# The head's small product: tokens as weights, or the head as weights in four column strips and a transpose

## What was changed

The head becomes the weights (24 columns), and the moving side is 128 tokens per product; the four groups of tokens go into the four column strips, so that one 128x128 tile of PSUM holds the four results, 32 rows apart. ACT copies that tile to SBUF, over the first quarter of `bx_sb`, and PE transposes it into the second quarter of the same PSUM bank, tokens on the partitions again, where the routing reads it with a stride of 32 numbers in place of 24. On PE, `turn_strips` stands some products behind `multiply_head`; in batch 0 a weight product that stood ahead of `multiply_head` now stands behind it.

```diff
@@ -172,7 +172,10 @@
         h_ps = bx_ps[:, 0:P]
         heads_ps = tok_ps[:, 0:BATCH * SPREAD]
         head_ps = heads_ps.rearrange("p (b h) -> p b h", b=BATCH)
-        hold_ps = tok_ps[:, 0:SUB * HOLD].rearrange("p (s h) -> p s h", s=SUB)
+        strips_ps = tok_ps[:, 0:P]
+        turned_ps = tok_ps[:, P:2 * P]
+        hold_ps = turned_ps.rearrange("p (s h) -> p s h", s=SUB)
+        strips_sb = bx_sb[:, 0:P]
 
         ids_loaded = sem("ids_loaded")
         a_loaded = sem("a_loaded")
@@ -214,6 +217,8 @@
         bx_done = sem("bx_done")
         bx_ready = sem("bx_ready")
         hold_done = sem("hold_done")
+        strips_done = sem("strips_done")
+        strips_ready = sem("strips_ready")
         step = sem("step")
         shifted = sem("shifted")
         exp_ready = sem("exp_ready")
@@ -441,6 +446,11 @@
                     act.wait_ge(hold_done, b)
                 act.activation(bx_sb[:, :], bx_ps[:, :], ACT.Copy).then_inc(bx_ready, 1)
 
+            def copy_strips(b):
+
+                act.wait_ge(strips_done, b + 1)
+                act.activation(strips_sb, strips_ps, ACT.Copy).then_inc(strips_ready, 1)
+
             def exp(b):
                 act.wait_ge(shifted, b + 1)
                 act.activation(exp_sb[:, :, :], shift_sb[:, :, :], ACT.Exp).then_inc(exp_ready, 1)
@@ -456,35 +466,42 @@
             middle_g(1)
             copy_m(1, 0)
             copy_bx(0)
+            copy_strips(0)
             exp(0)
             high_g(2)
             copy_zt(0)
             middle_g(2)
             copy_bx(1)
             copy_m(2, 0)
+            copy_strips(1)
             exp(1)
             copy_zt(1)
             copy_bx(2)
+            copy_strips(2)
             exp(2)
             copy_zt(2)
             high_g(3)
             middle_g(3)
             copy_m(3, 0)
             copy_bx(3)
+            copy_strips(3)
             exp(3)
             copy_zt(3)
             copy_bx(4)
             copy_m(0, 1)
+            copy_strips(4)
             exp(4)
             copy_m(3, 1)
             copy_zt(4)
             copy_bx(5)
             copy_m(1, 1)
+            copy_strips(5)
             exp(5)
             copy_m(2, 1)
             copy_zt(5)
             for b in range(6, BATCH):
                 copy_bx(b)
+                copy_strips(b)
                 exp(b)
                 copy_zt(b)
             store_half(act, 1)
@@ -680,12 +697,21 @@
                 mm.then_inc(bx_done, 1)
 
             def multiply_head(b):
+
                 pe.wait_ge(bx_ready, b + 1)
                 if b > 0:
+                    pe.wait_ge(strips_ready, b)
+                tokens = bx_sb[:, :].rearrange("p (j t) -> p j t", j=STRIPS)
+                for j in range(STRIPS):
+                    mm = pe.matmul(strips_ps[QUAD * j:QUAD * j + HOLD, :], head_sb[:, place(b), :], tokens[:, j, :], start=True, stop=True)
+                mm.then_inc(strips_done, 1)
+
+            def turn_strips(b):
+
+                pe.wait_ge(strips_ready, b + 1)
+                if b > 0:
                     pe.wait_ge(z_ready, SUB * b)
-                for t in range(SUB):
-                    mm = pe.matmul(hold_ps[:, t, :], bx_sb[:, t * P:(t + 1) * P], head_sb[:, place(b), :], start=True, stop=True)
-                mm.then_inc(hold_done, 1)
+                pe.transpose(turned_ps, strips_sb, ident_sb[:, :]).then_inc(hold_done, 1)
 
             def turn_z(b):
                 for t in range(SUB):
@@ -743,9 +769,10 @@
             set_copied(0, 0)
             multiply_m(1, 0)
             multiply_b(0)
-            multiply_w(2, 2)
             pe.wait_ge(head_ready, 1 + ROUNDS)
             multiply_head(0)
+            multiply_w(2, 2)
+            turn_strips(0)
             multiply_w(2, 3)
             turn_z(0)
 
@@ -761,6 +788,7 @@
             multiply_m(2, 0)
             multiply_head(1)
             multiply_w(3, 1)
+            turn_strips(1)
             set_copied(2, 0)
             multiply_out(0, 8, 12)
             turn_z(1)
@@ -770,7 +798,9 @@
             multiply_b(2)
             multiply_out(1, 4, 5)
             multiply_head(2)
-            multiply_out(1, 5, 12)
+            multiply_out(1, 5, 7)
+            turn_strips(2)
+            multiply_out(1, 7, 12)
             turn_z(2)
             multiply_w(3, 3)
 
@@ -787,7 +817,9 @@
             multiply_b(3)
             multiply_out(2, 8, 9)
             multiply_head(3)
-            multiply_out(2, 9, 14)
+            multiply_out(2, 9, 10)
+            turn_strips(3)
+            multiply_out(2, 10, 14)
             turn_z(3)
             multiply_out(2, 14, 16)
 
@@ -800,6 +832,7 @@
                 multiply_head(b + 1)
                 set_copied(one, 1, 1)
                 multiply_out(b, 4, 6)
+                turn_strips(b + 1)
                 set_copied(one, 1)
                 multiply_m(other, 1)
                 multiply_out(b, 6, 8)
@@ -812,7 +845,9 @@
                 multiply_b(b + 1)
                 multiply_out(b, 4, 5)
                 multiply_head(b + 1)
-                multiply_out(b, 5, 13)
+                multiply_out(b, 5, 6)
+                turn_strips(b + 1)
+                multiply_out(b, 6, 13)
                 turn_z(b + 1)
                 multiply_out(b, 13, 16)
             multiply_out(BATCH - 1, 0, CH - 1)
```

## The computation

```python
Bx  = einsum('bni,bri->bnr', x, B[ids])          # 16 numbers per token
c   = einsum('bnr,bor->bno', Bx, A[ids])
result = einsum('bnd,od->bno', c, W_base) + b_base
logits = einsum('bnd,ed->bne', c, W_gate)        # 8 per token
probs  = softmax(logits)
top_p, top_i = top_k(probs, 2);  top_p /= sum(top_p)
route_w = sum(one_hot(top_i, 8) * top_p[..., None], axis=-2)
h   = einsum('bnd,erd->bner', c, A_ffn)
delta = einsum('bner,eor->bno', h * route_w[..., None], B_ffn)
out = x + result + delta
```

## Baseline

| what | value |
|---|---|
| time, median of 3 | 241.41 us (241.37 to 241.7) |
| the profiled execution's own time | 240.89 us |
| its span | 239.2 us |
| PE busy | 232.4 us (97%) |
| PE weight load (PEld) busy | 100.3 us (42%) |
| DVE busy | 126.9 us (53%) |
| ACT busy | 35.2 us (15%) |
| chain that ended last | PE 91%, DMA 5% |
| of it head product, L687 | 3% |
| of it turning z, L693 | 1% |
| head product, 64 instructions | 8.1 us busy, 264 ns mean |
| its weight loads, 64 of 128x128 | 8.1 us busy, 191 ns mean |
| granted TensorE clock | 1.0 of full speed |

### One profiled run, no edit

One profiled execution on the slowest core, in us unless ns is written; L12 is line 12 of the kernel. 1 busy time (PEld: TensorE's weight loads), 2 busy tenths in 40 slices (PEclk: granted clock), 3 DMA queues, 4 the chain that ended last, 5 costly groups with the idle time before them and its releaser, 6 DMA issues.

```text
span 239.2 us, 2957 instructions
## 1 busy us (share of the span) xinstructions
PE 232.4 (97%) x1135; PEld 100.3 (42%) x1135; DVE 126.9 (53%) x260; ACT 35.2 (15%) x68; POOL 23.3 (10%) x50
## 2 busy tenths in 40 slices
PE   7899999999999999999999999999999999999993
PEld 3334743434442443444343533343344254354441
DVE  0101320200755464394783980985298389579983
ACT  2110003131300400102300104300430000010000
POOL 2101010000002000100020030012001101101000
PEclk9999999999999999999999999999999999999999
DMA  5999999999999999999999999999979986824996
GB/s 198 309 409 418 413 417 421 422 418 419 418 419 423 423 420 422 423 423 425 355 387 427 426 419 427 385 390 322 340 301 374 333 349 264 349 93 197 394 373 263
DMA packets 16576, 88.57 MB, mean 370 GB/s; under 512 B 2290, under 2 KB 5490, under 8 KB 6578
## 3 DMA queue, kind: packets, MB, share of 16 engines
q1 hardware_dynamic: 10514, 58.00, 61.1%
q0 software_dynamic: 4160, 29.62, 29.9%
q10 hardware_dynamic: 1888, 0.75, 1.2%
HBM read 54.82 MB, written 33.55 MB: 369 GB/s over the span
## 4 chain that ended last, share of the span: by engine, by line
PE 91%; DMA 5%; SPq 1%; DVE 0%; issue 0%; DVEq 0%
PE out_ps L710 31%; PE g_ps L650 21%; PE g_ps L710 16%; PE bx_ps L679 12%; DMA m_sb<-WT 5%; PE out_ps L665 3%; PE tok_ps L687 3%; PE out_ps L660 2%; PE tok_ps L725 2%; PE bx_ps L693 1%; SPq L238 1%; PE g_ps L665 0%; DVE x_sb L598 0%; PE g_ps L660 0%; PE tok_ps L733 0%
## 5 line engine op out<-in xcount | busy, mean ns | idle before, releaser
L710 PE MATMUL out_ps<-zt_sb,m_sb 128*128 128x512 f32 x168 | 77.7, 597 | 0.0
L598 DVE SCALAR_TENSOR_TENSOR x_sb<-out_ps,bias_sb,x_sb 128x512 f32<-128x512 f32 x74 | 53.5, 748 | 15.3 <-PE out_ps L710 11.2
L650 PE MATMUL g_ps<-m_sb,a_sb 128*128 128x512 f32 x128 | 57.4, 597 | 1.1 <-DVE a_sb L246 0.9
L710 PEld LDWEIGHTS out_ps<-zt_sb,m_sb 128*128 128x128 f32 x168 | 31.0, 190 | 39.1 <-issue 35.5
L710 PE MATMUL g_ps<-zt_sb,m_sb 128*128 128x512 f32 x86 | 41.9, 599 | 0.0
L650 PEld LDWEIGHTS g_ps<-m_sb,a_sb 128*128 128x128 f32 x128 | 23.5, 190 | 30.0 <-issue 28.2
L598 DVE SCALAR_TENSOR_TENSOR x_sb<-g_ps,bias_sb,x_sb 128x512 f32<-128x512 f32 x37 | 27.2, 748 | 14.0 <-PE g_ps L710 12.2
L679 PE MATMUL bx_ps<-x_sb,b_sb 128*32 128x512 f32 x224 | 26.0, 595 | 0.0
L710 PEld LDWEIGHTS g_ps<-zt_sb,m_sb 128*128 128x128 f32 x86 | 15.7, 190 | 19.3 <-issue 17.6
L386 POOL DMA_DIRECT2D out<-x_sb x24 | 12.8, 534 | 99.7 <-DVE x_sb L598 99.7
L436 ACT ACTIVATE m_sb<-out_ps 128x512 f32<-128x512 f32 x28 | 14.5, 602 | 25.6 <-PE out_ps L665 25.6
(11 more groups left out here) (79 smaller groups left out, 102.4 us busy)
## 6 DMA issues: line engine op xcount, KB each, us to landing
x_sb<-xT SPq DMA_DIRECT2D x28, 1024.0 KB, 14.9
out<-x_sb POOLq DMA_DIRECT2D x24, 1024.0 KB, 9.4
m_sb<-WT SPq DMA_DIRECT2D x16, 1024.0 KB, 12.1
out<-x_sb SPq DMA_DIRECT2D x7, 512.0 KB, 3.0
m_sb<-xT SPq DMA_DIRECT2D x3, 1024.0 KB, 17.6
out<-m_sb POOLq DMA_DIRECT2D x3, 1024.0 KB, 9.4
m_sb<-EgT SPq DMA_DIRECT2D x1, 1088.0 KB, 11.1
be_sb<-BeT SPq DMA_DIRECT2D x1, 1024.0 KB, 13.0
```

The costliest lines, as they stand in the source:

```text
L598: dve.scalar_tensor_tensor(out=x, in0=out_bank[OUT_BANK[n]][:, :], scalar=bias_sb[:, c:c + 1], in1=x, op0=ALU.add, op1=ALU.add).then_inc(o ...
L650: mm = pe.matmul(g_ps[q % 2][:, :], a_sb[:, c, :, :].rearrange("p b r -> p (b r)"), w_ring[:, s, i, :], start=(c == 0), stop=(c == CH - 1))
L710: pe.matmul(out_bank[OUT_BANK[n]][:, :], m_sb[:, b // STRIPS, c // QC, b % STRIPS, (c % QC) * P:(c % QC + 1) * P], zt_sb[:, b % Z_SLOTS, : ...
```

## A guess before measuring

It took PE to bound the kernel (chain of waits 91% PE), summed 0.4 - 0.25 + 1.65 - 0.15 + 0.2 to about +1.8 us, and predicted 243.1 us, range 241.5 to 244.4, with chance 0.81 of slower.

## On the chip

Run time went up by 0.87%.

The changed kernel took 243.6 us (243.01 to 246.35, 5 runs) against 241.41 us: a ratio of 1.0087, 95% interval 1.0045 to 1.0129, so it is slower. In a second comparison it took 245.39 us (244.11 to 246.4, 4 runs) against 241.19 us: 1.0163, 1.0118 to 1.0209.

The account below looks back on a forecast made before the run.

Parts of the forecast that it names:

- PE has no slack: Batch 2, first output behind the routing: a bank frees at about 104.7 us, just when PE comes for it.
- batch 2's bank: Batch 2: the routing's result comes about 1.65 us later, so PE waits about 1.65 us, swallowing the batch's own gain.
- the term of batch 4, +0.1 us: Batch 4: the strips' copy queues on ACT behind four copies of 2.06 us, a net loss of 0.1 us.
- The price of strips and turning: PE, each batch: passes 0.2 us, entering and leaving strips 0.3, turning about 0.2; estimated 0.75 for 0.90 us, gaining 0.15.
- Batch 0: Head product follows its projection at once and waits for ACT's 0.60 us copy, hidden before by a weight product: net +0.4.
- Batch 1: The batch gains 0.25 us.
- Batch 3: The batch gains 0.15 us.
- Batch 5: As in batch 4, the strips' copy queues on ACT behind four copies of 2.06 us: net +0.1 us.
- Batches 6 and 7: The routing is delayed by one output product less, and these batches roughly break even.
- The sum of the forecast: Whole kernel: 0.4 - 0.25 + 1.65 - 0.15 + 0.2, given as about +1.8 us.

## Looking back

### Why the prediction was right in its verdict, and short in its sum

**The main cause.** The changed kernel is slower because its routing starts later, and that makes PE wait twice. In batch 2 PE waits 1.8 us for a PSUM bank that DVE frees only behind the routing (1.6 us net of the batch's own gain); in batch 4 it waits, through ACT's copies, for a store of batch 2's x that batch 3's late routing delays (in two traces batch 4 lost 1.2 and 1.4 us, of which 1.1 and 1.3 us go with the store). Together with small terms they make 2.9 and 3.1 us in these traces, counted from batch 0 to the end. With both removed, the bank by letting DVE finish two outputs ahead of the routing, the store by giving batch 3 its old product back, the rest of the new form left the end 0.12 us earlier than in the kernel before, by the same count, and the time at 241.55 against 241.21 us, where the changed kernel had taken 245.39 against 241.19 us. With the first removed alone, the time was already 241.93 us; the second wait's share is shown by the traces and not by the times.

**What was right: PE has no slack, and batch 2's bank decides.** The prediction read that the chain was 91% PE, that DVE came back from batch 2's routing at 103.94 us and freed the bank just when PE came for it, and that the new form would delay the routing by two outputs and a turning. It put the wait at 1.65 us; PE waited 1.77 us, 1.57 us net. With two lines moved on DVE and PE's program as it was, batch 2 went from a loss of 1.56 us to a gain of 0.47 us. In batch 2 alone, the new form cost the whole 1.56 us and took the kernel to 243.71 us against 241.19 us; the rest of that is, in its trace, 1.30 us in the first loads, which the change doesn't touch.

**What failed: the term of batch 4, +0.1 us.** The prediction saw there a queue on ACT (the strips' copy behind four copies of 2.06 us) and left it at that. It didn't ask what those four copies wait for. They write m over the place of x of batch 2, third quarter, whose store must have landed. The store's issue and the products to be copied, in the kernel before with the time to landing, and the products in the changed kernel:

```profile
137.69 0.53 POOL L386 DMA_DIRECT2D out<-m_sb  x1 [9.71 <-DVE m_sb L598]
DMA to landing us min/median/max: 9.4/9.4/9.4
146.02 1.14 PE L665 MATMUL out_ps<-be_sb,hd_sb 32*32 32x512 f32 x32
...
149.82 1.14 PE L682 MATMUL out_ps<-be_sb,hd_sb 32*32 32x512 f32 x32
```

Before, the store was issued at 137.69 us and landed 9.4 us later, at 147.09 us; the products to be copied ended at 147.16 us. So it had no more than 0.1 us to spare, and no wait in the profile showed it, since the copies were released by PE. Batch 3's routing, delayed by one output and a turning, delays the finishes behind it: the store went out 3.2 us ahead of batch 4's projection in place of 4.0 us, at 142.30 us, and landed at 152.34 us, 1.4 us after the products had ended at 150.96 us. Of this, 0.8 us are the later issue and 0.6 us a slower landing, 10.0 in place of 9.4 us. With batch 3 taken back to the old form the store went out 4.0 us ahead again and landed in time, and the batch lost 0.11 us.

That is the size forecast, 0.1 us, but by luck: PE didn't wait for the strips' copy behind the queue. The head product now takes 0.35 us where it took 1.00 us, so PE comes early to the outputs behind it and waits 0.47 us for the first of the four copies.

The landing itself varies, and the prediction had no term for that either. Over eight traces, of the two kernels and five variants, the store took 9.6 to 10.0 us where batch 3 had the new form (three traces) and 8.1 to 9.4 us where it had the old one (five). The products left it 8.7 us in the first case and 9.5 us in the second. Whether the slower landing comes with the change or by chance isn't shown.

**The price of strips and turning was a little high.** The prediction put them at 0.75 us against 0.90 us for the old product. The 8 passes took 0.35 us, the output behind them 1.05 us where one normally takes 0.86 us, and the turning 0.12 us: 0.66 us. The prediction's pieces, 0.2 us for the passes and 0.3 us for getting in and out of the strips, are borne out in sum (0.35 + 0.19 = 0.54 us). The Trainium skill says in TensorEngine Tiling (Array Packing), "Key Properties", that a change of the tiling mode drains TensorE, while the tiles work side by side. The trace agrees: eight weight loads and eight passes ran within 0.42 us from 101.85 us on, and the output's weights behind them, loaded ahead otherwise, were loaded only from 102.20 us on, when the passes ended.

**The small terms.** Batch 0, where the head product waits for ACT's copy at once: +0.4 us forecast, 0.26 us measured. Two kernels that keep the old form in batch 0 are 0.25 us faster there than the kernel before, which has a gap of 0.19 us on PE that neither they nor the changed kernel have; against them the new form costs 0.5 us. Batch 1: -0.25 us forecast, -0.27 us measured, in the full change and with batch 1 alone changed. Batch 3: -0.15 us forecast; PE gained 0.23 us up to the turning of z and gave 0.13 us back behind it. Batch 5: 0.1 us forecast, 0.11 us measured, by the same early wait of 0.47 us and not by the queue. Batches 6 and 7: even by the forecast; 0.08 and 0.07 us were lost, each in a short wait for the first bank behind the routing.

**What stays open.** The sum of the forecast was 1.8 us (its terms add up to 1.85 us, which from 241.41 us gives 243.3 us and not 243.1 us); the traces give 2.9 and 3.1 us from batch 0 on; the times give 2.2 us in one comparison and 4.2 us in the other. The first loads, which no edit touches, explain part: up to batch 0 the eight traces, that of before included, spread over 2.34 us, and that of the kernel with batch 1 alone changed was 0.07 us late. Executions of the changed kernel of which there is no trace took as little as 243.01 us, 1.7 us above the lowest of before, which is less than both waits together. Whether the store landed in time in those can't be told, but a landing of 8.1 to 8.5 us, as three other traces have it, would have met even the later issue. So that 243.1 us came as close to 243.6 us is in part luck: a term was missing, and a store or a start was kinder than in the traces.

### What to carry to other kernels

When a change puts a step of latency between two engines, price the engine behind it too: follow what it releases late, bank by bank and store by store, beyond the batch where the change is made. A handover that waits for nothing in the profile can still be tight to 0.1 us; compare when the other condition came true, not just who is named as the releaser. And when a routing comes later, let the engine that waits for it do first what already lies ready: two lines moved on DVE gave back 2.03 us of batch 2 without touching the change.

### What the runs showed of the hardware

PE's granted clock stayed at full speed, 2.4 GHz, through both waits (0.993 to 1.0 of it as the mean of any run), so the waits cost their own length and nothing behind them. One store of 1 MB issued by GpSimd in the middle of the kernel took 8.1 to 10.0 us to land in eight traces (9.4 us in the kernel before, 10.0 and 9.8 us in the changed one), and that spread, 1.9 us, is far more than the 0.1 us that the kernel before had to spare for it. The first loads moved the whole kernel by up to 2.34 us between traces whose edits come long after them.
